# Another unit-by-unit order for TensorE inside an attention step

**Trace summary.** The page is one execution under the profiler, slowest core; times in us unless marked ns, Lnnn a source line. Parts: engine busy times, 40 slices in busy tenths (PEclk is TensorE's granted clock), DMA queues, the critical chain, the costliest instruction groups (busy, mean ns, idle before and its releaser), DMA issues.

```text
span 695.3 us, 17688 instructions
## 1 busy us (share of the span) xinstructions
PE 636.4 (92%) x7401; PEld 318.2 (46%) x7401; DVE 523.6 (75%) x884; ACT 440.7 (63%) x590; POOL 218.1 (31%) x178
## 2 busy tenths in 40 slices
PE   2379999988889999999999999999999999999895
PEld 1247543335445554545455454545454453433232
DVE  6887267756867888788788878887887887776638
ACT  3583211118767877687877778787877777766550
POOL 3567100101721142024114112320331146228765
PEclk9599999999999999999999999999999999999998
DMA  9941511220121120212012111202141122125143
GB/s 321 279 113 50 145 53 61 102 85 32 41 64 45 41 80 18 73 45 72 28 56 73 35 59 43 87 9 75 53 166 38 40 82 77 49 65 200 69 147 122
DMA packets 48507, 57.29 MB, mean 82 GB/s; under 512 B 19492, under 2 KB 25900, under 8 KB 48172
## 3 DMA queue, kind: packets, MB, share of 16 engines
q1 hardware_dynamic: 46124, 51.97, 23.2%
q10 hardware_dynamic: 2304, 4.20, 1.6%
HBM read 28.95 MB, written 9.10 MB: 55 GB/s over the span
## 4 chain that ended last, share of the span: by engine, by line
PE 77%; DVE 12%; issue 3%; ACT 2%; POOL 2%; SPq 2%; DMA 1%; ACTq 0%; DVEq 0%
PE accp L867 18%; PE fillp L768 12%; PE fillp L806 11%; PE stp L843 10%; DVE tops L1420 7%; PE stp L925 6%; PE fillp L783 6%; PE fillp L973 5%; PE stp L851 3%; PE fillp L817 2%; POOL qks L1614 1%; PE stp L934 1%; SPq L494 1%; PE stp L724 1%; PE stp L706 1%
## 5 line engine op out<-in xcount | busy, mean ns | idle before, releaser
L1420 DVE TENSOR_REDUCE tops<-fillp 128x4 f32<-128x512 f32 x576 | 371.4, 686 | 116.1 <-PE fillp L806 83.7
L1219 ACT ACTIVATE probs<-stp,exp_scale 128x1024 f32<-128x1024 f32 (+3 forms) x384 | 330.8, 896 | 76.3 <-PE stp L851 63.6
L867 PE MATMUL accp<-probs,va 128*32 128x512 f32 (+3 forms) x1536 | 164.6, 501 | 2.2 <-DVE raw L1456 2.2
L843 PE MATMUL stp<-qks 53*128 53x512 f16 (+3 forms) x768 | 128.8, 330 | 2.5 <-ACT probs L1219 2.5
L806 PE MATMUL fillp<-qks 51*128 51x512 f16 (+3 forms) x832 | 119.6, 314 | 11.9 <-DVE tops L1420 9.7
L768 PE MATMUL fillp<-xs,wqks 128*128 128x256 f16 (+1 forms) x696 | 96.3, 289 | 5.3 <-POOL wqks L1622 5.3
L843 PEld LDWEIGHTS stp<-qks 53*128 53x128 f16 x768 | 37.7, 93 | 99.8 <-issue 57.5
L1602 POOL CAST pieces<-qk 128x512 f16<-128x512 f32 x32 | 19.5, 610 | 196.7 <-ACT qk L1115 196.7
L768 PEld LDWEIGHTS fillp<-xs,wqks 128*128 128x128 f16 x696 | 64.3, 99 | 30.3 <-issue 11.9
L806 PEld LDWEIGHTS fillp<-qks 51*128 51x128 f16 x832 | 42.2, 93 | 76.8 <-DVE tops L1420 66.0
L851 PE MATMUL stp<-maskb,identb 64*128 64x64 bf16 (+1 forms) x1024 | 64.3, 202 | 0.0
(11 more groups left out here) (176 smaller groups left out, 562.6 us busy)
## 6 DMA issues: line engine op xcount, KB each, us to landing
qks<-pieces SPq DMA_DIRECT2D x192, 64.0 KB
g_d<-probs ACTq DMA_DIRECT2D x16, 256.0 KB, 2.0
att<-raw SPq DMA_DIRECT2D x32, 128.0 KB
sc<-inv_d SPq DMA_DIRECT2D x7, 512.0 KB
probs<-in_L_attn_hidden_states SPq DMA_DIRECT2D x2, 1024.0 KB, 11.5
att<-w_qk SPq DMA_DIRECT2D x1, 2048.0 KB, 12.4
wqk<-w_qk SPq DMA_DIRECT2D x8, 256.0 KB, 3.1
xs<-g_d SPq DMA_DIRECT2D x2, 1024.0 KB, 6.6
```

The source lines that it names most:

```text
L843: m = pe.matmul(stp[pairs.n % 2][:, j, 0:w], k_of(u, j, ROWS_ALL, pair, kb * P, (kb + 1) * P), q_of(u, j, ROWS_ALL, pair, (c + 1) * CH - w ...
L867: m = pe.matmul(accp[VC * h:VC * (h + 1), CH - w:CH], va[b][:, kb, g * HG + h, :], probs[(exps.n // 2 - 1) % 3][:, h, 0:w], start=(kb == 0 ...
L1219: act.activation(buf[:, 2 * pair:2 * pair + 2, 0:w], stp[i % 2][:, :, 0:w], ACT.Exp, scale=exp_scale[:, 0:1]).then_inc(s_exp, 1)
L1420: dve.tensor_reduce(tops[:, at:at + CT], bank[:, :].rearrange("p (s n) -> p s n", n=P), AX.X, ALU.max)\
```

**Old kernel.**

| what | value |
|---|---|
| median of 3 runs | 696.38 us |
| the profiled execution, its own time | 697.31 us |
| its span in the trace | 695.3 us |
| granted TensorE clock, mean | 0.978 |
| TensorE matmul busy | 636.4 us (92%) |
| VectorE busy | 523.6 us (75%) |
| ScalarE busy | 440.7 us (63%) |
| GpSimd busy | 218.1 us (31%) |

**Task.**

```python
qkv = xn @ w_attn + b_attn
scores = jnp.einsum('bqhd,bkhd->bhqk', q, k) * SCALE
scores = jnp.where(causal, scores + slopes * rel, -jnp.inf)
attn = jax.nn.softmax(scores, axis=-1)
s = jnp.einsum('bhqk,bkhd->bqhd', attn, v).reshape(B, S, HIDDEN) @ w_proj + b_proj
g = silu(xn @ kernel + bias + lora(xn))
x = x + s * g
```

**Patch.** The order of a step is now read from a table, one string per unit: S0 and S1 are the two halves of the scores of unit n+1, X is the fill of Q/K/V, M one pair of maxima, PV the product of unit n. Trips 0 to 2 (12 of the 16 steps) get a new order and new units for the fills; the last trip's entry spells out the order and the fills of before. VectorE and ScalarE follow the same tables. The number of score halves, pairs, fills and PVs of a step stays as it was.

```diff
-FILL = {0: ("qk", 0), 2: ("qk", 1), 4: ("qk", 2), 6: ("qk", 3), 7: ("neg",), 8: ("v", 0), 10: ("v", 1)}
-WEIGHTS_AT = 3
-EMPTY = {n + 1: what for n, what in FILL.items()}
+ORDERS = (("S0 X S1 M PV M", "S0 PV M S1", "S0 X M S1 PV M", "S0 X PV S1", "M S0 X M PV S1 M", "S0 X S1 M PV M",
+           "S0 S1 M PV M", "S0 S1 PV", "S0 M X S1 M PV M", "S0 S1 PV", "M S0 S1 PV M", "S0 PV S1 M"),
+          ("S0 X S1 M PV", "S0 M X S1 PV M") * (len(UNITS) // 2))
+FILLED = ({0: ("qk", 0), 2: ("qk", 1), 3: ("qk", 2), 4: ("qk", 3), 5: ("v", 0), 7: ("neg",), 8: ("v", 1)},
+          {0: ("qk", 0), 2: ("qk", 1), 4: ("qk", 2), 6: ("qk", 3), 7: ("neg",), 8: ("v", 0), 10: ("v", 1)})
+WQK_AT, WV_AT = 3, (1, 3)
...
-def count_of(n):
-
-    return 2 * PER_UNIT // 3 * (1 + n % 2)
-
-
-def maxes_of(n, near, far):
-
-    at = sum(map(count_of, range(n % HALF_U)))
-    if n < HALF_U:
-        return [(1, HALF_M + at + i) for i in range(0, count_of(n), 2)] if near else []
-    return [(2, at + i) for i in range(0, count_of(n), 2)] if far else []
+def pairs_of(last, n):
+    return ORDERS[last][n].split().count("M")
+
+
+def maxes_of(last, n, near, far):
+
+    at = sum(pairs_of(last, i) for i in range(n))
+    both = [(1, HALF_M + i) for i in range(0, HALF_M, 2)], [(2, i) for i in range(0, HALF_M, 2)]
+    wanted = (both[0] if near else [None] * (HALF_M // 2)) + (both[1] if far else [None] * (HALF_M // 2))
+    return [m for m in wanted[at:at + pairs_of(last, n)] if m]
...
             def step(trip, u, last):
                 plan = Plan(trip, u)
                 for n in range(NU):
-                    todo = maxes_of(n, plan.near, plan.far)
...
-                    scores(0)
-                    if n % 2:
-                        maxes()
-                    fill(trip, u, n, plan, 0)
-                    fill(trip, u, n, plan, 1)
-                    if last:
-                        for i, k in PROJ_AT.get((u, n), ()):
-                            in_ring(i, k)
-                    scores(1)
-                    if n % 2 == 0:
-                        maxes()
-                    pv_part(trip, u, n)
-                    maxes()
+                    todo = maxes_of(last, n, plan.near, plan.far)
+                    for what in ORDERS[last][n].split():
+                        pair = what == "S1"
+                        if what in ("S0", "S1") and n < NU - 1:
                             score_part(trip, u, n + 1, pair)
-                        elif plan.neg:
+                        elif what in ("S0", "S1") and plan.neg:
                             score_part(trip, (u + 1) % STEPS, 0, pair)
-
-                    def maxes():
-                        if todo:
+                        if what == "M" and todo:
                             ahead, i = todo.pop(0)
                             max_pair(trip, u + ahead, i)
...
+                        if what == "X":
+                            fill(trip, u, n, plan, 0)
+                            fill(trip, u, n, plan, 1)
...
+                        if what == "PV":
+                            pv_part(trip, u, n)
                     fill(trip, u, n, plan, 2)
...
-                        if pair == 0 and n == WEIGHTS_AT and not last and u == 2:
+                        if pair == 0 and n == WV_AT[last] and not last and u == 2:
                             wv_out(trip)
...
-                    todo = maxes_of(n, plan.near, plan.far)
-                    for j in range(count_of(n)):
-
-                        if plan.neg and n == HALF_U:
-                            for link in (0, 1) if j == 0 else (2,) if j == 1 else ():
+                    todo = maxes_of(last, n, plan.near, plan.far)
+                    for j in range(2 * pairs_of(last, n)):
+
+                        if plan.neg:
+                            done = j + 2 * sum(pairs_of(last, i) for i in range(n))
+                            for link in (0, 1) if done == HALF_M else (2,) if done == HALF_M + 1 else ():
                                 neg_part(trip, link)
```

More of the change, by code:

```diff
@@ L954, in fill @@
             def fill(trip, u, n, plan, part):
-                what, *at = FILL.get(n, ("",))
+                what, *at = FILLED[trip == DTS - 1].get(n, ("",))
                 if what == "qk" and plan.qk and part < 2:
@@ L1004, in step @@
                 for n in range(NU):
-                    todo = maxes_of(n, plan.near, plan.far)
-                    def scores(pair):
-                        if n < NU - 1:
+                    todo = maxes_of(last, n, plan.near, plan.far)
+                    for what in ORDERS[last][n].split():
+                        pair = what == "S1"
+                        if what in ("S0", "S1") and n < NU - 1:
                             score_part(trip, u, n + 1, pair)
-                        elif plan.neg:
+                        elif what in ("S0", "S1") and plan.neg:
                             score_part(trip, (u + 1) % STEPS, 0, pair)
-                    def maxes():
-                        if todo:
+                        if what == "M" and todo:
                             ahead, i = todo.pop(0)
                             max_pair(trip, u + ahead, i)
-                    scores(0)
-                    if n % 2:
-                        maxes()
-                    fill(trip, u, n, plan, 0)
-                    fill(trip, u, n, plan, 1)
-                    if last:
-                        for i, k in PROJ_AT.get((u, n), ()):
-                            in_ring(i, k)
-                    scores(1)
-                    if n % 2 == 0:
-                        maxes()
-                    pv_part(trip, u, n)
-                    maxes()
+                        if what == "X":
+                            fill(trip, u, n, plan, 0)
+                            fill(trip, u, n, plan, 1)
+                        if what == "X" and last:
+                            for i, k in PROJ_AT.get((u, n), ()):
+                                in_ring(i, k)
+                        if what == "PV":
+                            pv_part(trip, u, n)
                     fill(trip, u, n, plan, 2)
@@ L1192, in empty @@
             def empty(trip, u, n, plan):
-                what, *at = EMPTY.get(n, ("",))
+                what, *at = FILLED[trip == DTS - 1].get(n - 1, ("",))
                 if what == "qk" and plan.qk:
@@ L1220, in step @@
                                        scale=exp_scale[:, 0:1]).then_inc(s_exp, 1)
-                        if pair == 0 and n == WEIGHTS_AT and not last and u < 2:
+                        if pair == 0 and n == WQK_AT and not last and u < 2:
                             wqk_out(trip, u)
-                        if pair == 0 and n == WEIGHTS_AT and not last and u == 2:
+                        if pair == 0 and n == WV_AT[last] and not last and u == 2:
                             wv_out(trip)
```

**After the run.** Run time went up by 5.7%.

The changed kernel takes 734.32 us, the median of 4 runs (730.63 to 735.82), against 694.19 us (691.86 to 697.49) for the kernel before on the same chip: a ratio of 1.0566, with a 95% interval from 1.0498 to 1.0635. By this ratio it is some 39 us slower.

A forecast was written before the change was run, and what follows sets the result against it. TensorE was taken to set the pace, with no work removed. Fewer switches between kinds of matmul win 6 us over 12 steps, the waits come out near zero: 696.4 minus 6, about 690.5 us, between 679 and 700.

The forecast's parts named there:

- What bounds the kernel: Where the change acts, TensorE sets the pace: busy 97.61 of 100 us, VectorE 83.39, ScalarE 77.06.
- The saving on switches between kinds of matmul: TensorE's trips from row halves to whole rows fall from 19 to 17 a step, about 0.25 us each: 6 us won.
- The two single durations behind the estimate: Two score matmuls take 0.32 us behind a PV, 0.22 behind maxima; a fill takes 1.42 us against 1.28 by its columns.
- The waits, taken to net out near zero: TensorE's waits for VectorE, some 0.7 us a step: longer gaps in most units against packed maxima, sum near zero.
- The dense maxima around the negated ones: Two pairs of maxima each in units 5 and 6: about 1 us of waiting expected.
- the longer gaps elsewhere: The new order gives VectorE longer gaps in most units, set against the waiting at the packed maxima.
- PV ahead of the second half of the scores: Delays that half by a PV, but ScalarE catches up under the fill that follows such units: near zero.
- the way to the other side: Dense maxima in units 5 to 8 and PV-first units each add about 1 us a step: 705 us; slower chance 0.17.

**Why the prediction was wrong.**

The forecast was 690.5 us, from 679 to 700, with 0.17 for slower; measured were 734.3.

- **What bounds the kernel** was read rightly: TensorE, 97.61 of 100 us busy before. But so full an engine has little to win, and much to lose, from an order that only moves waits.
- **The saving on switches between kinds of matmul** (0.5 us a step, 6 us in all) was mis-sized. Without its listed waits a step takes 30.72 us in the new order, measured with the V weights taken up two units later and the inverse sums computed one unit earlier than the change has them, and 30.82 us in the old: 0.1 us a step, about 1 us in all. The list may leave short waits out (see the end of this part), so the size can't be read more closely. The two single durations behind the estimate are still there in the changed kernel's chain (start us, duration us, what):

```profile
383.63 0.36 PE accp L871 x8
...
384.65 0.22 PE stp L847 x2
384.87 1.42 PE fillp L772 x12
...
387.60 0.32 PE stp L847 x2
```

  And the PV (`accp`) that now stands right behind a fill comes no cheaper for it: its 0.36 us for 128 columns continue the 1.00, 0.78 and 0.57 us that PVs of 512, 384 and 256 columns take behind matmuls on half the rows, with the same 0.21 us or so for each 128 columns.
- **The waits, taken to net out near zero,** are the step that failed. From 170 to 640 us, TensorE's waits for VectorE went from 10.8 to 23.4 us (23.1 and 0.3) and those for ScalarE's evacuations from 2.3 to 16.2 us. The prediction weighed the new order on TensorE, ScalarE and VectorE, and left out what else the diff moves: the places where ScalarE and VectorE take up what a transfer brings, and the fills' units.
  1. *The main cause.* The V weights are prepared in unit 1 and not in unit 3, before their load has landed. ScalarE stood for them 3 times, 11.2 us in all, the evacuation of a fill stood behind it in order, and TensorE idled up to 4.26 us and then ran at a granted clock of 0.50. With that one number put back the kernel took 717.4 us in place of 734.3: 16.9 of some 39 us. The same number in the kernel before made it 10.0 us slower.
  2. *The inverse sums.* The new order has no maxima in unit 7, so VectorE came to the inverse sums 1.3 to 1.8 us before they were back from memory. Computed one unit sooner, on top of that repair of the weights, they gave back 7.9 us. These two are the repairs named below.
  3. *The fills, moved together into units 2 to 5.* With both repairs the kernel takes 709.6 us, and some 14 are left. With both repairs and the old order in each unit, so that the fills stand in their new units alone, it took 715.9 us against 693.6 before: units 6, 7 and 9 to 11 have no fill, and VectorE is busy 90% of units 6 to 11 and holds TensorE up.
- **The dense maxima around the negated ones** were forecast to wait about 1 us a step, and do, 1.04 us with both repairs, where the kernel before lists no wait at that place. The error was to set the longer gaps elsewhere against that: a steady step lists 1.42 to 1.81 us of waits where it had 0.71. The first changed step pays more, a wait of 2.90 us and a low clock around it. But spreading the pairs of maxima as before is no cure while the fills stay where they are: with that and both repairs the kernel took 715.2 us, not 709.6.
- **PV ahead of the second half of the scores** was called near zero, and a loss in the way to the other side. It is a gain: with PV put behind the second half in those four units the changed kernel took 744.4 us, 10 us more, and TensorE's wait for VectorE grew by 7.5 us.
- **The way to the other side** (dense maxima and PV ahead of the second half, about 1 us of waiting each a step, 705 us) had the direction right. It named neither of the two transfers, nor the fills' units.

Of the 14 us that both repairs leave, the traces show where they are: 6.6 us at the start, up to the second changed step, and 7.8 us in the ten steps' time behind it (0.8 us a step), less 1.7 us where the last trip begins.

What stays open: whether the change's order of maxima and PV wins anything back against the old order, once the fills stand in the new units (709.6 against 715.9 us), as the intervals of the two ratios overlap. Listed idle times are also less than some of the loss: TensorE's waits from 170 to 640 us are 26.1 us in the kernel with both repairs, 12 more than before. With the old order and the fills in the new units they are 25.7 us, again about 12 more, for a loss of 22. The Trainium skill, page "Perfetto Trace Analysis", section "Tensor Engine Instruction (MATMUL, LD_WEIGHTS)", says that a matmul's end in the trace is computed and not observed. Short waits may hide under such ends: in the half that VectorE holds up, TensorE counts as busy for 13.15 us where 15.72 less two fills make 12.8.

**What to carry to other kernels.**

When a diff moves the place in a program at which an engine takes up something that a transfer brings, compare that place with the time the transfer lands, and follow what stands behind it in the same engine's order; a shift of one preparation by two units cost 16.9 of some 39 us here. Spread the busiest engine's work in which the second busiest has no part (here TensorE's fills, against VectorE's maxima) evenly between the pieces that the second busiest must serve: averages of 97% and 83% hide that half a step can change its bottleneck. A trace of before shows waits that exist, not the slack of the waits that don't: read landing times against first uses too.

**What the runs showed of the hardware.**

TensorE's clock made a wait dearer than its length: behind 4.25 us without matmuls the granted clock was 0.50 for another 4.40 us at least, which cost some 2.2 us more. In the kernel before with the V weights taken up in unit 1, a stretch with 1.11 us busy in 3.80 was followed by the low clock as well: the mean granted clock was 0.83 in the first 2.2 us of the work that followed, and 0.50 in the next 2 us. Twelve transfers of 64 KB, issued one after another by SyncE's queue, took 8.40 us to issue, so that the V weights' load behind them stood longer for its turn than the 3.4 us that its data took.
